# Another order for the stage between attention and feed-forward, with the next image's first six score units inside it

## The chip, the cores and the metric

The kernel runs on one core of a Trainium2 chip. Its time is the device time of one launch in microseconds; the median of three runs stands for the kernel. The profile is of one execution more.
## The reference

For each of 8 images, x of 4096 tokens by 192 channels, two layers are computed in fp32:

```
q, k, v = x @ w_q, x @ w_k, x @ w_v            # 24 columns each
x1  = x + gamma * (softmax(q k^T) @ v) @ w_o   # 4096 x 4096 scores, not scaled
xn  = layernorm(x1) * norm_w + norm_b
g   = mean over channels of xn
d   = argmax of a small network on the mean absolute gradients of g   # 1 of 4 scan orders
h   = gelu(conv3(scan_d(xn) @ fc1^T + fc1_b))  # 384 channels, three taps along the sequence
out = x1 + h @ fc2^T + fc2_b
```

The scan order d is known only when the whole of x1 of the image is. The softmax subtracts each query's maximum, which is found from a first pass over the scores.

## The kernel before

An image goes through three stages, `attention`, `turn` and `feed_forward`. A loop on each engine runs them for images b = 0 to 6; image 7 stands behind the loop, and `turn(None, 0)` in front of it prepares image 0. Each engine has its own program in a fixed, hand-written order; semaphores alone tie them together (PE, DVE, ACT and POOL do their work strictly in the order written). An image has NCH = 8 chunks of 512 tokens. PSUM is one tensor `PS` of 8 banks of 512 fp32 columns.

**Attention** (b) goes over 8 query chunks: 32 key tiles each of scores (L932), exponential (L459), and sums by values in bank 6 (L904), with the maximum pass of later queries between them (L851, reduced by DVE in L573). The output of chunk j (L875, from `PVS`, into bank 7), the addition to x (`add_layer0`), the statistics (`token_statistics`), the normalisation (`normalise`) and the transposition of the normalised x (`transpose_xn`, `copy_xnt`) lie inside the attention of chunk j + 1. What is left of the last chunk falls to the turn.

**The turn** (b, n = b + 1) does two things. For image n it makes q, k and v, chunk by chunk: PE transposes x of a chunk into two banks (`transpose_x`, L817: banks 0 and 1 for even chunks, 2 and 3 for odd), ACT copies the one bank and DVE the other to `XTC` (L386, L549), PE multiplies by the weights (`project`, L828, banks 4 and 5), ACT takes the high parts of q, k and v out (`high_parts`, three copies), DVE the low parts (`low_parts`, L555 and L557), PE transposes v (`v_by_key`, L838, bank 6) and DVE copies it (`copy_v`, L563 and L564). For image b it finishes the last chunk and finds the direction: output projection in two halves, addition, statistics on POOL (L328 to L352), normalisation, two transpositions, three small matmuls (L982, L983, L987) and two chains of tiny DVE operations (`direction_scores`, `choose_direction`). PE reads the direction from SBUF with `value_load` (L1009) and branches on it in `hidden`.

**Feed-forward** (b, n) computes per chunk `hidden` (L1027, banks 5, 4, 3), the taps on ACT and DVE (L492, L721, L728), GELU (L498) and `project_out` (L1056, banks 6 and 7). The next image's first 24 score units (AHEAD; a unit is one query tile by 1024 keys, two matmuls in two banks, and one DVE maximum of 1.2 us) are spread over it. Units 0 to 5 need only the first two chunks of keys: PE does 0 and 1 ahead of `hidden(0)`, 2 and 3 between `hidden(0)` and `hidden(1)`, 4 and 5 behind `hidden(1)`, in bank pairs 0, 2, 0, 6, 0, 6; units 6 to 23 come in the loop behind it, all in banks 0 and 1. For image 0, all 24 units follow the first turn.

SP's queue carries loads of x (`load_x`, one per chunk, from chunk 2 on each behind the transposition of two chunks before), the copies of q and k parts between partitions (`copy_parts`), the query tiles (`first_tiles`, `first_window`) and the stores.

## Time and profile before

| what | value |
|---|---|
| median of 3 runs | 2871.74 us (2870.63 to 2872.43) |
| the profiled execution's own time | 2867.23 us |
| its span, first to last instruction | 2865.3 us |
| mean granted clock | 0.961 |
| busy: PE, DVE, ACT, POOL | 93%, 67%, 67%, 14% of the span |
| PE idle behind "issue", L1027 (all `hidden`) | 19.8 us |
| PE waiting for DVE X (L738), L1056 | 26.9 us |

The times in the table's first rows are of whole launches. "Busy" is the share of the span in which an engine has an instruction under way; a high share of PE does not mean full speed, since its matmuls take longer at the lower clock. The span falls into a start (to 87 us), seven rounds of some 350 us, and the last image. In the first round the turn lies between 301 and 340 us, the feed-forward behind it to 434 us.

### The profile page before, as it was taken

The page shows a single profiled execution, that of the slowest core. Times are in us where ns is not written, and L with a number is a line of the kernel's source. Part 1 is how long each engine was busy: PE and PEld are TensorE (multiplying, and loading weights), DVE is VectorE, ACT ScalarE, POOL GpSimd, SP SyncE. Part 2 cuts the span into 40 slices and gives each one's busy share as a digit, 9 for nine tenths or more (in the row PEclk, how much of TensorE's full clock was granted, in tenths as well). Part 3 has the DMA queues.
Part 4 walks back from the last instruction along what each step waited for, and adds up shares of the span by engine and source line. Part 5 has one row for each costly group of instructions (what it writes and reads, how often), then busy time and mean ns, then how long its engine had stood idle before and what let it go on. Part 6 is the DMA issues. An engine that isn't in the chain of part 4 may idle for free. (4 is left out here: it accounts for less than half of the span.)

```text
span 2865.3 us, 47980 instructions
## 1 busy us (share of the span) xinstructions
PE 2671.6 (93%) x12668; PEld 1497.5 (52%) x12668; DVE 1923.4 (67%) x3021; ACT 1920.5 (67%) x3324; POOL 407.4 (14%) x1356
## 2 busy tenths in 40 slices
PE   6999899998999988999889998999999999999978
PEld 3454465544655456554565545655456554555536
DVE  5786486755777467784767846787376873777725
ACT  3577656785577855777557775577755777567755
POOL 0022100221012200122001220012200222002220
PEclk8899999999999999999999999999999999999989
DMA  3000311012100021001210011100211002110001
GB/s 97 23 26 15 85 37 32 26 31 69 48 27 21 29 74 44 26 23 43 58 45 26 26 53 49 46 21 25 73 35 42 26 18 76 32 42 27 22 6 44
DMA packets 140966, 112.31 MB, mean 39 GB/s; under 512 B 9546, under 2 KB 135466, under 8 KB 140810
## 3 DMA queue, kind: packets, MB, share of 16 engines
q1 hardware_dynamic: 140810, 110.35, 13.4%
q8 instruction: 83, 1.36, 0.2%
q14 instruction: 73, 0.60, 0.1%
HBM read 51.60 MB, written 25.17 MB: 27 GB/s over the span
## 5 line engine op out<-in xcount | busy, mean ns | idle before, releaser
L573 DVE TENSOR_REDUCE MP<-PS 128x1 f32<-128x1024 f32 (+1 forms) x1024 | 1219.1, 1220 | 439.7 <-PE PS L851 439.6
L459 ACT ACTIVATE PE_<-PS 128x512 f32<-128x512 f32 x2048 | 1107.4, 596 | 384.6 <-PE PS L932 377.0
L932 PE MATMUL PS<-QA,KA 128*128 (+1 forms) x2048 | 733.4, 439 | 24.1 <-ACT PE_ L459 17.2
L851 PE MATMUL PS<-KA,QC 128*128 128x512 f32 (+1 forms) x2048 | 671.3, 434 | 15.4 <-issue 12.6
L932 PEld LDWEIGHTS PS<-QA,KA 128*128 128x128 f32 x2048 | 349.2, 190 | 566.4 <-ACT PE_ L459 489.8
L904 PE MATMUL PS<-PE_,V 128*32 128x512 f32 x4096 | 547.3, 606 | 0.2
L851 PEld LDWEIGHTS PS<-KA,QC 128*128 128x128 f32 x2048 | 385.2, 196 | 127.8 <-issue 44.8
L1027 PE MATMUL PS<-XNT,W 96*128 (+1 forms) x768 | 362.9, 625 | 19.8 <-issue 19.8
L328 POOL TENSOR_TENSOR TMP<-ST 128x4 f32<-128x4 f32 x192 | 36.1, 205 | 2042.3 <-DVE ST L607 2042.3
L1056 PE MATMUL PS<-W,T 128*128 128x192 f32 x1536 | 284.0, 339 | 39.3 <-DVE X L738 26.9
L1056 PEld LDWEIGHTS PS<-W,T 128*128 128x128 f32 x1536 | 265.3, 198 | 63.2 <-ACT T L498 55.1
L1027 PEld LDWEIGHTS PS<-XNT,W 96*128 96x128 f32 x768 | 150.3, 200 | 198.9 <-issue 194.3
L492 ACT ACTIVATE T<-HB,CB,CW 128x512 f32<-128x512 f32 x192 | 142.5, 806 | 105.7 <-PE PS L1056 105.0
L484 ACT ACTIVATE HB<-PS,FB 128x512 f32<-128x512 f32 x192 | 123.1, 680 | 115.8 <-PE PS L1027 115.8
L904 PEld LDWEIGHTS PS<-PE_,V 128*32 128x32 f32 x4096 | 80.6, 108 | 150.6 <-issue 119.0
L415 ACT ACTIVATE XN<-X,nmr,rstd 128x192 f32 (+1 forms) x256 | 139.0, 549 | 27.3 <-POOL nmr L346 26.8
L358 POOL TENSOR_TENSOR X<-X,B 128x768 f32 x64 | 116.4, 1818 | 246.3 <-ACT XN L415 246.3
L721 DVE SCALAR_TENSOR_TENSOR T<-HB,CW,T 128x512 f32<-128x512 f32 x192 | 132.7, 748 | 26.1 <-ACT T L492 26.1
L328 POOL TENSOR_TENSOR TMP<-TMP,CST 128x4 f32<-128x4 f32 x448 | 137.6, 318 | 15.0
L728 DVE SCALAR_TENSOR_TENSOR T<-HB,CW,T 128x512 f32<-128x512 f32 x192 | 132.9, 748 | 6.3 <-DVE HB L715 4.2
L828 PE MATMUL PS<-XTC,WQKV 96*96 96x512 f32 x256 | 124.4, 608 | 9.9 <-DVE XTC L549 9.3
L549 DVE COPY XTC<-PS 96x512 f32<-96x512 f32 x64 | 43.5, 679 | 126.5 <-PE PS L817 122.7
(89 smaller groups left out, 1662.8 us busy)
## 6 DMA issues: line engine op xcount, KB each, us to landing
XL<-in_x SPq DMA_DIRECT2D x64, 384.0 KB, 3.6
XR<-in_x SPq DMA_DIRECT2D x64, 384.0 KB, 3.3
out_x<-X SPq DMA_DIRECT2D x64, 384.0 KB, 2.6
QC<-QA SPq DMA_DIRECT2D x208, 64.0 KB, 1.8
QA<-QA SPq DMA_DIRECT2D x64, 128.0 KB, 2.4
KA<-KA SPq DMA_DIRECT2D x64, 128.0 KB, 2.4
QC<-QA SPq DMA_DIRECT2D x8, 384.0 KB, 2.9
W<-in_fc SPq DMA_DIRECT2D x2, 288.0 KB
```

Of the source, the lines that this page charges most:

```text
L328: pool.tensor_tensor(out, x, y, how).then_inc(pool_step, 1)
L415: nc.scalar.activation(XN[:, t, :, 0:HC], X1[:, bass.ds(j * TC + t, 1), :].rearrange("p a (k c) -> p (a k) c", k=2), ACT.Identity, bias=nm ...
L459: nc.scalar.activation(PE_[:, t % PS_SLOTS, :], PS[:, score_bank(j, t), :], ACT.Exp).then_inc(exp_done, 1)
L492: ins = nc.scalar.activation(T[:, s, m, :], HB[:, s, m, 1:CH + 1], ACT.Identity, bias=CB[:, m:m + 1], scale=CW[:, m, 1:2])
L573: nc.vector.tensor_reduce(where, PS[:, bank:bank + 2, :], AX.XY, ALU.max).then_inc(max_done, 1)
L721: ins = nc.vector.scalar_tensor_tensor(T[:, s, m, :], HB[:, s, m, 0:CH], CW[:, m, 0:1], T[:, s, m, :], ALU.mult, ALU.add)
L728: ins = nc.vector.scalar_tensor_tensor(T[:, s, m, :], HB[:, s, m, 2:CH + 2], CW[:, m, 2:3], T[:, s, m, :], ALU.mult, ALU.add)
L851: ins = nc.tensor.matmul(PS[:, bank + h, :], QC[:, slot * P:(slot + 1) * P], keys, start=True, stop=True)
L904: ins = nc.tensor.matmul(PS[g * G:(g + 1) * G, 6, :], V[:, t, :], PE_[:, t % PS_SLOTS, :], start=(q == 0), stop=(q == NQ - 1))
L932: nc.tensor.matmul(PS[:, score_bank(j, t), :], KA[:, t * P:(t + 1) * P], QA[:, bass.ds(j * CH, CH)], start=True, stop=True).then_inc(s2_do ...
L1027: ins = nc.tensor.matmul(place(m), W1[:, k, m * P:(m + 1) * P], view(k), start=(k == 0), stop=(k == 1))
L1056: ins = nc.tensor.matmul(PS[:, 6 + h, t * C:(t + 1) * C], T[:, s, m, (2 * h + t) * P:(2 * h + t + 1) * P], W2[:, m, :], start=(m == 0), st ...
```

## The change

- `transpose_x` writes every chunk into banks 0 and 1, and one ACT copy of 1024 columns takes both to `XTC`; DVE copies no transposed x any more. A chunk's transposition waits for the copy of the chunk before. One semaphore, `xtc_ready`, stands where two did.
- Both halves of the last chunk's output projection come right behind the first transposition, one in bank 7 and one in bank 6, and DVE does both additions and both statistics first of all in the turn. `RS` has a place for each half.
- Normalisation is at chunks 2 and 3 of the turn (it was 3 and 4), the gradient products at 3 and 4 (5 and 6), the two transpositions of normalised x behind them at 5 and 6 (they were at 4 and at the end), `direction_scores` and `choose_direction` at 4 and 5 (6 and 7).
- Units 0 to 5 of image n are in the turn: 0, 1, 2 at chunks 5, 6, 7, unit 3 ahead of the last `v_by_key`, 4 and 5 at the end; all in banks 2 and 3, each behind the maximum of the one before. The direction is read ahead of units 4 and 5.
- For image 0 the first turn holds units 0 to 5 as well.
- SP issues `first_window` one store earlier.

PE at the end of the turn and the head of the feed-forward. Before (L828 `project` of chunk 7, L838 `v_by_key` of chunks 6 and then 7, L890 transposition of normalised x, L851 units, L1009 the load of the direction):

```order
L828 MATMUL PS<-XTC,WQKV 96x512 x2
L838 MATMUL PS<-ident,VT 128x32 x4
L890 MATMUL PS<-ident,XN 96x128 x4
L999 ISA
L845 ISA
L851 MATMUL PS<-KA,QC 128x512 x2
L845 REGISTER_ALU
L851 MATMUL PS<-KA,QC 128x512 x2
L838 MATMUL PS<-ident,VT 128x32 x4
L1007 ISA
L1009 TENSOR_LOAD DI
L1009 ISA x2
```

Now, from behind `v_by_key` of chunk 6 on (L838 is now a unit, L825 `v_by_key` of chunk 7, L998 the load of the direction):

```order
L832 REGISTER_ALU
L838 MATMUL PS<-KA,QC 128x512 x2
L832 REGISTER_ALU
L838 MATMUL PS<-KA,QC 128x512 x2
L825 MATMUL PS<-ident,VT 128x32 x4
L996 ISA
L998 TENSOR_LOAD DI
L998 ISA x2
L832 REGISTER_ALU
L838 MATMUL PS<-KA,QC 128x512 x2
L832 REGISTER_ALU
L838 MATMUL PS<-KA,QC 128x512 x2
```

Four units (2, 3, 4, 5) stand there now where there were two, the last transposition of normalised x has moved up, and the load stands ahead of the last two units instead of directly ahead of `hidden(0)`.

DVE at the head of the turn. Before (L549 copies transposed x, L555 and L557 are low parts, L589 to L595 the addition of one half, L607 its statistics):

```order
L549 COPY XTC<-PS 96x512
L547 REGISTER_ALU
L548 REGISTER_ALU
L549 COPY XTC<-PS 96x512
L555 TENSOR_TENSOR QA<-PS,QA 32x512
L557 SCALAR_TENSOR_TENSOR KA<-PS,ident,KA 32x512
L587 REGISTER_ALU
L589 RECIPROCAL RS<-PS 128x2
L593 TENSOR_TENSOR GY<-PS,RS 128x2
L595 SCALAR_TENSOR_TENSOR X<-PS,RS,XR 128x192 x2
L607 BN_STATS ST<-X 128x6 x2
L547 REGISTER_ALU
```

Now (L579 to L585 are an addition, L597 the statistics, L545 and L547 the low parts):

```order
L577 REGISTER_ALU
L579 RECIPROCAL RS<-PS 128x2
L583 TENSOR_TENSOR GY<-PS,RS 128x2
L585 SCALAR_TENSOR_TENSOR X<-PS,RS,XR 128x192 x2
L577 REGISTER_ALU
L579 RECIPROCAL RS<-PS 128x2
L583 TENSOR_TENSOR GY<-PS,RS 128x2
L585 SCALAR_TENSOR_TENSOR X<-PS,RS,XR 128x192 x2
L597 BN_STATS ST<-X 128x6 x4
L544 ISA
L545 TENSOR_TENSOR QA<-PS,QA 32x512
L547 SCALAR_TENSOR_TENSOR KA<-PS,ident,KA 32x512
```

All of the last chunk's DVE work now precedes the first low parts; before, its two halves were behind the low parts of chunks 0 and 1.

```diff
+U_FROM = 5
+U_LATE = NCH - U_FROM
...
         def ahead_bank(quarter, k):
-            return (0, 2, 0, 6, 0, 6)[k] if isinstance(quarter, int) and quarter == 0 else 0
+            return 2 if isinstance(quarter, int) and quarter == 0 else 0
...
-                with sp.Fori(0, NCH - 2) as c:
+                with sp.Fori(0, NCH - 3) as c:
                     store(b, c)
                 first_window(b + 1)
-                store(b, NCH - 2)
-                store(b, NCH - 1)
+                for c in range(NCH - 3, NCH):
+                    store(b, c)
...
                 act.wait_ge(proj_done, n * NCH + (c + 1))
-                nc.scalar.activation(XTC[:, c % 2, 0, :], PS[0:HC, 2 * (c % 2), :], ACT.Copy).then_inc(xtc_a, 1)
+                nc.scalar.activation(XTC[:, c % 2, :, :], PS[0:HC, 0:2, :], ACT.Copy).then_inc(xtc_ready, 1)
...
                     if n is not None:
                         if c < NCH - 1:
                             copy_xt(n, c + 1)
-                    if b is not None and c == 4:
-                        for t in range(TC // 2, TC):
-                            normalise(b, NCH - 1, t)
-                    if n is not None:
                         high_parts(n, c)
                     if b is not None:
-                        if c == 3:
-                            for t in range(TC // 2):
+                        if c in (2, 3):
+                            for t in range(2 * (c - 2), 2 * (c - 1)):
                                 normalise(b, NCH - 1, t)
-                        if c == 4:
-                            copy_xnt(b, NCH - 1, 0)
-                if b is not None:
-                    copy_xnt(b, NCH - 1, 1)
+                        if c in (5, 6):
+                            copy_xnt(b, NCH - 1, c - 5)
             def maximum_row(b, j):
...
                     dve.wait_ge(stored, b * (16 * NCH) + 16)
                 dve.wait_ge(o_done, n + (h + 3))
-                ov = PS[:, 7, 0:2 * OX].rearrange("p (t c) -> p t c", c=OX)
-                nc.vector.reciprocal(RS[:, :], ov[:, :, C]).then_inc(rs_ready, 1)
+                ov = PS[:, bank, 0:2 * OX].rearrange("p (t c) -> p t c", c=OX)
+                nc.vector.reciprocal(RS[:, h, :], ov[:, :, C]).then_inc(rs_ready, 1)
                 dve.wait_ge(rs_ready, n + (h + 1))
                 if h == 0:
                     dve.wait_ge(gs_ready, b * NCH + j + 1)
...
                 nc.vector.tensor_copy(DI[:, :], DF[:, :]).then_inc(dir_ready, 1)
             def turn(b, n):
+                if b is not None:
+                    add_layer0(b, NCH - 1, 0)
+                    add_layer0(b, NCH - 1, 1, 6)
+                    token_statistics(b, NCH - 1, 0)
+                    token_statistics(b, NCH - 1, 1)
+                for c in range(NCH):
+                    if n is not None and c >= 1:
+                        low_parts(n, c - 1)
+                        copy_v(n, c - 1)
+                    if b is not None:
+                        if c == 2:
+                            gradient_input(b)
+                        if c == 3:
+                            gradient_sums(b)
+                        if c == 4:
+                            direction_scores(b)
+                        if c == 5:
+                            choose_direction(b)
+                    if c >= U_FROM:
+                        ahead(n, 0, (c - U_FROM,))
+                ahead(n, 0, (U_LATE,))
                 if n is not None:
-                    copy_xt(n, 0)
-                for c in range(NCH):
-                    if n is not None:
-                        if c < NCH - 1:
-                            copy_xt(n, c + 1)
-                    if b is not None and c == 6:
-                        direction_scores(b)
-                    if b is not None and c == 7:
-                        choose_direction(b)
-                    if n is not None:
-                        low_parts(n, c)
-                        if c >= 1:
-                            copy_v(n, c - 1)
-                    if b is not None:
-                        if c in (0, 1):
-                            add_layer0(b, NCH - 1, c)
-                            token_statistics(b, NCH - 1, c)
-                        if c == 4:
-                            gradient_input(b)
-                        if c == 5:
-                            gradient_sums(b)
-                if n is not None:
+                    low_parts(n, NCH - 1)
                     copy_v(n, NCH - 1)
+                ahead(n, 0, range(U_LATE + 1, FIRST))
             def halos(b, c, s):
...
                     for k in range(2):
-                        ins = nc.tensor.transpose(PS[0:HC, 2 * u + k, t * P:(t + 1) * P],
+                        ins = nc.tensor.transpose(PS[0:HC, k, t * P:(t + 1) * P],
                                                   XL[:, u, t, k * HC:(k + 1) * HC], ident[:, :])
                 ins.then_inc(xt_done, 1)
...
                 u = c % 2
                 pe.wait_ge(low_done, n * NCH + (c + 1))
-                pe.wait_ge(xtc_a, n * NCH + (c + 3))
-                pe.wait_ge(xtc_v, n * NCH + (c + 3))
+                pe.wait_ge(xtc_ready, n * NCH + (c + 3))
...
                     scores_for_max(n, quarter * FIRST + k, k, quarter, ahead_bank(quarter, k),
-                                   1 if isinstance(quarter, int) and quarter == 0 else 2)
+                                   2)
             def maximum_row(b, j):
...
+            def output_projection(b, j, h, bank=7):
                 if h == 0:
                     pe.wait_ge(pvs_ready, b * NCH + j + 2)
                     pe.wait_ge(xnt_a, b * (2 * NCH) + j * 2)
-                pe.wait_ge(x1_ready, b * (2 * NCH) + j * 2 + (h + 2))
+                if h == 0 or bank == 7:
+                    pe.wait_ge(x1_ready, b * (2 * NCH) + j * 2 + (h + 2))
                 for t in range(2):
-                    ins = nc.tensor.matmul(PS[:, 7, t * OX:(t + 1) * OX], PVS[:, (2 * h + t) * P:(2 * h + t + 1) * P],
+                    ins = nc.tensor.matmul(PS[:, bank, t * OX:(t + 1) * OX], PVS[:, (2 * h + t) * P:(2 * h + t + 1) * P],
                                            WO[:, :], start=True, stop=True)
                 ins.then_inc(o_done, 1)
...
             def turn(b, n):
                 if n is not None:
                     transpose_x(n, 0)
+                if b is not None:
+                    output_projection(b, NCH - 1, 0)
+                    output_projection(b, NCH - 1, 1, 6)
                 for c in range(NCH):
                     if n is not None:
                         if c < NCH - 1:
                             transpose_x(n, c + 1)
                         project(n, c)
                         if c >= 1:
+                            if b is not None and c == 1:
+
+                                pe.wait_ge(x1_ready, b * (2 * NCH) + 2 * NCH + 2)
+                                carry(pe)
                             v_by_key(n, c - 1)
                     if b is not None:
-                        if c in (0, 1):
-                            output_projection(b, NCH - 1, c)
-                        if c == 4:
-                            transpose_xn(b, NCH - 1, 0)
-                        if c == 5:
+                        if c == 3:
                             pe.wait_ge(g_ready, b + 1)
-                            pe.wait_ge(xnt_a, b * (2 * NCH) + 2 * NCH - 1)
                             nc.tensor.matmul(PS[:, 7, 0:NT], wdiff[:, :], GG[:, :], start=True, stop=True)
                             nc.tensor.matmul(PS[:, 7, NT:2 * NT], swap[:, :], GG[:, :],
                                              start=True, stop=True).then_inc(diff_done, 1)
-                        if c == 6:
+                        if c == 4:
                             pe.wait_ge(sa_ready, b + 1)
                             nc.tensor.matmul(PS[:, 7, 0:2], mean_w[:, :], SA[:, :], start=True, stop=True).then_inc(mean_done, 1)
+                        if c == 5:
+
+                            pe.wait_ge(scores_taken, b + 1)
+                            transpose_xn(b, NCH - 1, 0)
+                        if c == 6:
+                            transpose_xn(b, NCH - 1, 1)
+                    if n is not None and c >= U_FROM:
+                        if c == U_FROM:
+
+                            pe.wait_ge(parts_copied[0], n * 64 + 64)
+                            pe.wait_ge(first_loaded, n * 16 + 16)
+                            carry(pe)
+                        scores_ahead(n, 0, (c - U_FROM,))
+                if n is not None:
+                    scores_ahead(n, 0, (U_LATE,))
+                    v_by_key(n, NCH - 1)
+                direction = None
                 if b is not None:
-
-                    pe.wait_ge(scores_taken, b + 1)
-                    transpose_xn(b, NCH - 1, 1)
-
-            def feed_forward(b, n):
+                    pe.wait_ge(dir_ready, b * 2 + 2)
+                    carry(pe)
+                    direction = pe.value_load(DI[0:1, 0:1], min_val=0, max_val=15)
                 if n is not None:
-
-                    pe.wait_ge(xtc_a, n * NCH + (NCH + 2))
-                    pe.wait_ge(xtc_v, n * NCH + (NCH + 2))
-                    pe.wait_ge(parts_copied[0], n * 64 + 64)
-                    pe.wait_ge(first_loaded, n * 16 + 16)
-                    scores_ahead(n, 0, (0, 1))
-                    v_by_key(n, NCH - 1)
+                    scores_ahead(n, 0, range(U_LATE + 1, FIRST))
+                return direction
+
+            def feed_forward(b, n, direction):
+                if n is not None:
                     pe.wait_ge(low_done, n * NCH + (NCH + 2))
                     pe.wait_ge(v_ready, n * NCH + (NCH + 1))
                 pe.wait_ge(xnt_a, b * (2 * NCH) + 2 * NCH)
...
-                                pe.wait_ge(max_done, n * PAIRS + (2 + 2))
+                                pe.wait_ge(max_done, n * PAIRS + (FIRST + 2))
                             if apart:
...
                             ahead(*between[h])
                 hidden(0)
-                ahead(0, (2, 3))
                 hidden(1)
-                ahead(0, (4, 5))
...
                 project_out(NCH - 1, 1)
             turn(None, 0)
-            v_by_key(0, NCH - 1)
-            pe.wait_ge(xtc_a, NCH + 2)
-            pe.wait_ge(xtc_v, NCH + 2)
-            pe.wait_ge(first_loaded, 16)
-            for unit in range(AHEAD):
+            for unit in range(FIRST, AHEAD):
                 if unit % FIRST == 0:
                     pe.wait_ge(parts_copied[unit // FIRST], 64)
                 scores_for_max(0, unit, unit % FIRST, unit // FIRST, 2 * (unit % 2), 1)
             maximum_row(0, 0)
             with pe.Fori(0, B - 1) as b:
                 attention(b)
-                turn(b, b + 1)
-                feed_forward(b, b + 1)
+                direction = turn(b, b + 1)
+                feed_forward(b, b + 1, direction)
             attention(B - 1)
-            turn(B - 1, None)
-            feed_forward(B - 1, None)
+            direction = turn(B - 1, None)
```

## Rows read from the trace of the kernel before

**Rows 1.** Windows of the first turn; busy us per engine, granted clock third from the end.

```profile
325.00:330.00 5.00, 4.32 (x26) 2.80 (x26) 3.64 (x12) 3.30 (x7) 0.00 (x0) 1.00 0.14 33
...
335.00:340.00 5.00, 3.07 (x12) 2.03 (x10) 4.08 (x13) 0.59 (x1) 0.00 (x0) 0.50 0.31 70
340.00:345.00 5.00, 4.68 (x6) 2.11 (x7) 0.86 (x1) 0.69 (x1) 0.00 (x0) 0.50 0.17 38
```

**Rows 2.** PE in order of time, first turn: start, length, line, idle before.

```profile
301.09 1.95 PE L817 MATMUL PS<-ident,XL 128*96 128x128 f32 x16
...
309.44 0.93 PE L875 MATMUL PS<-WO,PVS 128*128 128x194 f32 x4 [0.44 <-DVE X L595]
310.21 1.04 PE L817 MATMUL PS<-ident,XL 128*96 128x128 f32 x8
311.08 1.88 PE L828 MATMUL PS<-XTC,WQKV 96*96 96x512 f32 x4
312.89 0.43 PE L838 MATMUL PS<-ident,VT 32*128 32x32 f32 x4
...
340.31 7.85 PE L1027 MATMUL PS<-XNT,W 96*128 96x512 f32 x12 [2.09 <-issue]
```

**Rows 3.** Groups by line: busy us and mean ns of one, then idle before.

```profile
L498 ACT ACTIVATE T<-T 128x1536 f32<-128x1536 f32 x64 | 94.6, 1478 | 35.5 <-DVE T L728 35.3
L386 ACT ACTIVATE XTC<-PS 96x512 f32<-96x512 f32 x64 | 37.9, 592 | 22.9 <-PE PS L817 22.3
L557 DVE SCALAR_TENSOR_TENSOR KA<-PS,ident,KA 32x512 fp32r<-32x512 f32 x64 | 47.4, 741 | 0.9
L555 DVE TENSOR_TENSOR QA<-PS,QA 32x512 fp32r<-32x512 f32 x64 | 43.6, 681 | 62.1 <-ACT KA L394 61.2
L564 DVE COPY V<-PS 128x96 f32<-128x96 f32 x64 | 15.9, 248 | 0.0
```

**Rows 4.** Units and their maxima: at 2.4 GHz, then at 1.2 GHz (start).

```profile
417.01 0.77 PE L851 MATMUL PS<-KA,QC 128*128 x2
417.93 1.23 DVE L573 TENSOR_REDUCE MP<-PS 128x1024 f32 x1 [1.20 <-PE PS L851]
...
53.61 2.07 PE L851 MATMUL PS<-KA,QC 128*128 128x512 f32 x4
...
54.87 2.36 DVE L573 TENSOR_REDUCE MP<-PS 128x1 f32<-128x1024 f32 x2 [0.82 <-PE PS L851]
...
82.98 2.36 DVE L573 TENSOR_REDUCE MP<-PS 128x1 f32<-128x1024 f32 x2 [0.18 <-PE PS L851]
```

**Rows 5.** PE in order of time, head of the first feed-forward.

```profile
347.60 1.50 PE L851 MATMUL PS<-KA,QC 128*128 128x512 f32 x4
348.94 5.31 PE L1027 MATMUL PS<-XNT,W 96*128 96x512 f32 x12
...
361.38 2.22 PE L1056 MATMUL PS<-W,T 128*128 128x192 f32 x12 [0.57 <-ACT T L498]
```

**Rows 6.** The last image's turn, in order of time.

```profile
2754.10 0.17 DVE L589 RECIPROCAL RS<-PS 128x2 f32<-128x2 f32 x1 [16.68 <-PE PS L875]
...
2755.17 1.66 PE L875 MATMUL PS<-WO,PVS 128*128 128x194 f32 x4 [1.21 <-DVE X L595]
2755.25 0.62 DVE L607 BATCH_NORM_STATS2 ST<-X 128x6 f32<-128x192 f32 x2
...
2758.73 0.36 POOL L328 TENSOR_TENSOR TMP<-ST 128x4 f32<-128x4 f32 x2 [9.86 <-DVE ST L607]
...
2763.23 1.86 ACT L415 ACTIVATE XN<-X,nmr,rstd 128x192 f32<-128x192 f32 x4 [10.25 <-POOL nmr L346]
...
2764.22 0.24 DVE L648 TENSOR_SCALAR GG<-GS,nbm 128x32 f32<-128x32 f32 x1 [5.57 <-POOL GS L352]
...
2767.07 0.60 PE L982 MATMUL PS<-GG,wdiff 128*128 128x32 f32 x2 [0.78 <-ACT XNT L405]
...
2774.57 9.72 PE L1027 MATMUL PS<-XNT,W 96*128 96x512 f32 x17 [3.49 <-issue]
```

29 lines of the change are left out of this document (9 added, 20 removed).

## The prediction

> **What bounds the kernel now.** I read the page first: PE is busy nearly all the time, DVE and ACT two thirds of it, so only what shortens PE's row, or takes a stop out of it, counts. Then PE in order of time through one turn [rows 2]. From the first transposition of x (301.09) to `hidden(0)` (340.31) it is 39.2 us; the other six turns look the same within 0.3. In the middle the chunk's round is 0.87 for the transpositions (310.21 to 311.08), 1.81 for the projection (to 312.89) and 0.4 for v, so about 3.1 us times 8 is the floor of PE's own work for q, k and v; the rest is the last chunk's output and short stops. Just ahead of `hidden(0)` PE stops for 2.09, the load of the direction and the branch. Third, the windows [rows 1]: PE is at 2.4 GHz until 330 and at 1.2 GHz from 335 to 345, where it has 3.07 busy of 5 us before and 4.68 after the start of `hidden(0)`. So `hidden(0)` takes 7.85 [rows 2] where `hidden(1)` takes 5.31 [rows 5]. Behind the two hiddens, `project_out` of chunk 0 starts when GELU is done (0.57 of waiting for ACT T) [rows 5]; from there PE runs almost without a stop, so a start of that line that is earlier by some time moves the image by as much.
>
> **The change part by part.**
>
> *One copy in place of two.* Two copies of 512 columns beside each other take 0.59 on ACT and 0.68 on DVE (as L555, the same 512 columns). The 1024-column copy is not in the trace. Bounds: 0.59 (as one of 512) and 1.18 (two in a row). GELU's 1536 columns take 1478 ns and 512 columns 592 [rows 3], 0.87 ns a column, so I take 0.592 + 512 x 0.87 ns = 1.03. ACT's load for a chunk becomes 1.03 + 3 x 0.60 = 2.8 against PE's 3.1: covered. Where ACT also normalises (chunks 2 and 3, two tiles each, four take 1.86 [rows 6]), a chunk costs it 3.8, and PE, which now may not transpose chunk c + 1 before the copy of chunk c, waits. DVE loses 0.68 a chunk, of which nothing was PE's except short waits.
>
> *Schedule of the new turn*, in times of the first turn, with 0.03 us from the end of a matmul to ACT or DVE, 0.15 to a maximum, and 0.14 back to PE. Transposition 0 at 301.1 to 302.2, both output halves behind it (0.77 each, 309.44 to 310.21 [rows 2]) to 303.5; copy 0 to 303.3; transposition 1 at 303.5, projection 0 at 304.4, then rounds of 3.1: projections 1, 2, 3 start at 307.1, 310.2, 313.3. DVE has both additions (1.0 each) and statistics (0.55 each) done at 306.3, since nothing stands ahead of them any more; POOL needs 4.5 to ACT's start (2758.73 to 2763.23 [rows 6]), so the mean and scale are there at 310.9, ahead of their use at 313.9. ACT then has `high_parts` 2, two tiles, copy 4, `high_parts` 3, two tiles, copy 5: 2 x (1.8 + 0.97 + 1.03) = 7.6 from 312.1 to 319.7. The gradient products cost PE 0.46 and 0.25 in their old size and find their inputs ready. PE waits for copies 4 and 5 some 0.6 in all and starts transposition 6 at 319.9. Behind it: projection 5 (320.8), v 4, transposition of normalised x (0.5), unit 0, transposition 7 (324.1), projection 6, v 5, transposition of normalised x, unit 1 (327.7), projection 7 (328.3), v 6, unit 2 at 330.5. The query tiles are there by then: their DMAs hang on the low parts of chunk 1, which end near 312.4 in this schedule, 11 us ahead of unit 0.
>
> *The tail* is now a chain of PE and DVE, because units 2 to 5 share one bank pair. A unit costs 0.92 from its start to its maximum's at 2.4 GHz (417.01 to 417.93) and 1.26 at 1.2 GHz (53.61 to 54.87), the maximum 1.2 [rows 4]. Low parts are 0.68 + 0.74 and the copy of v 0.25 [rows 3]. Behind unit 2 (330.5) DVE does low parts and v of chunk 6 to 331.5, maximum 2 to 332.7; unit 3 332.9, maximum 334.1 to 335.3; unit 4 at 335.4; DVE low parts and v of chunk 7 to 337.1, maximum 4 to 338.3; unit 5 at 338.4, and `hidden(0)` behind it at 339.5. The load of the direction now stands before unit 4, so it hides behind maximum 3, and the branch behind unit 5: of the stop of 2.09 nearly nothing is left, but PE has stops of 1.7, 1.2 and 2 us in front of units 3, 4 and 5. Queued behind these waits are only v 7, the load and `hidden(0)`. So the turn ends 0.8 earlier than 340.3, although it holds four more units; I take 0.7. With the two bounds of the copy it is 0.3 to 1.2, and if the stops in front of the units are each 0.5 longer, minus 0.8.
>
> *Clock.* The tail gives PE 0.7 of work in some 2 us, less than the 3.07 of 5 of now. So I keep `hidden(0)` at 1.2 GHz for as long as now, and cost the clock at nothing.
>
> *Units 2 to 5 out of the feed-forward.* Each pair takes PE 1.34 (347.60 to 348.94 [rows 5]). The first pair stood between `hidden(0)` and `hidden(1)`, and goes for a gain of 1.34. The second stood behind `hidden(1)`, beside ACT's chain (hidden copy, table, tap, table, GELU), which ends with `project_out` at 361.38, 12.44 behind the start of `hidden(1)`. That chain does not get shorter, so the second pair gives 0: PE's wait of 0.57 becomes 1.9. DVE's four maxima there (4.8 us) were beside it too.
>
> *Start.* Now the 24 units begin at 53.6 and the last maximum ends at 85.3 (82.98 + 2.36 [rows 4]): 1.27 a unit. In the new order the single bank pair costs about 1.5 in the first chunks, units 0 and 1 add 1.4, and the serial units 2 to 5 end near 60.7; 18 units x 1.27 = 22.9 more give 83.6. Gain 1.7; with the first transpositions at full clock 3.0. I take 2.3.
>
> *Last image.* No q, k, v cover anything there. The second output half no longer waits for the first addition: additions and statistics end 1.3 earlier (now the four take 2754.10 to 2758.65 with waits between; without them 3.2). Then the gradient product no longer waits for the transposed normalised x: it had its input at 2764.46 and started at 2767.07 [rows 6]. Together 1.3 + 2.6 - 0.2 = 3.7, as the chain behind it to `hidden(0)` (7.5) stays; the two transpositions beside it need until about 2770 and hidden starts at 2770.9.
>
> *The queue of SP.* `first_window` one store earlier waits for the last unit, as now, and its tiles are first used some 15 us later; nothing.
>
> *Sum*: 7 x (0.7 + 1.34) = 14.3, and 2.3 and 3.7: 20.3 us, from 2867.2 of the profiled execution to 2846.9. The median of the runs lies 4.5 above it, so 2871.7 - 20.3 = 2851.4, stated as 2851.
>
> **The rivals.**
>
> A, the clock falls earlier (slower than before). If PE's stops for copies 4 and 5, and the units inside, bring it to 1.2 GHz before transposition 7 (324.1), what PE does from there to unit 2, 7 us at full clock, gets longer by a factor between 1.4 (a unit's 1.26 for 0.92 [rows 4]) and 2: 2.8 to 7 us a turn, taken as 4. Then 7 x (4 - 2.0) - 6 = +8: 2880. Against it: until 330 PE was at full clock with 4.32 busy of 5 [rows 1], and in my schedule the stretch from 320 to 330 is denser. It decides only if the fall comes ahead of transposition 7. The Trainium skill ("TensorE: Matmul & The Clock Gate", the section on a second failure mode, cycling through PSUM banks) says that short idles between groups of matmuls, which a queue of banks causes, make the clock swing. By it, one bank pair for six units speaks for A; rows 1 and 2 show a fall with no stop over 2.09 in that stretch, which agrees with the rule, and no row shows it ahead of 330.
>
> B, the turn gets nothing, or longer. The tail's waits cost more than I read from single rows, or ACT's copy is at its upper bound, or the branch still shows behind unit 5 (up to 2.09). Then the turn gives between 0 and -1.3: 7 x 0.7 + 6 = 11 at its middle, 2861. For it: the whole end hangs on one chain of semaphores.
>
> C, the clock stays up, since the load of the direction no longer stops PE. Then `hidden(0)` takes 5.31 and not 7.85, 2.5 more in each of seven images, and 0.4 in each of the slower units: about 20 us, 2831. Against it: the tail is thinner than now.
>
> D, the change does not do what it says: a unit in the turn waits for the query tiles or for the parts of k. They would have to come 5 us later than now; below 2 in 100.
>
> **How the numbers follow.** What a measurement of this kernel can tell from no change is 0.2%, 5.7 us. Forecast (2844 to 2858): 55%. B: 20%, three quarters of it below 2866. C: 11%. A: 9%. The rest, 5%, is what I don't price. The range 2836 to 2866 holds the forecast, most of B and a part of C. Faster 0.80, same 0.10 (B's end), slower 0.10 (A and a part of the rest).
>
> **What would show it.** In the profile of the changed kernel: a 1024-column copy of 1.03; the turn from first transposition to `hidden(0)` at 38.4; PE waiting for the copy near transpositions 5 and 6 and for maxima ahead of units 3, 4, 5; the idle time ahead of the first `hidden` under 0.5; `hidden(0)` of 7.3 to 7.9 with the half clock around it; `hidden(1)` directly behind it and a wait of 1.9 ahead of the first `project_out`; a last turn of 18 to 19 us. Wrong would be a half clock before 324, a full one at the tail, or a turn over 39.2.

## The result and the profile after

The changed kernel takes 2842.05 us in the median of four runs (2840.85 to 2844.15) against 2871.38 us; the ratio is 0.9898, with a 95% interval of 0.9881 to 0.9916. That is 29.3 us less; 20.3 had been forecast (2851, range 2836 to 2866). The profiled executions differ by 26.4: 2867.23 and 2840.85, spans 2865.3 and 2839.0. The profiled execution lay 4.2 us under the median before and 1.2 under it after, so about 3 of the 29.3 us are in no part of the two profiles.

The page of the kernel after, the busy row and three of the groups by line (L838 is the score units, L1027 `hidden`, L815 the projection):

```profile
span 2839.0 us, 47744 instructions
PE 2663.7 (94%) x12668; PEld 1491.0 (53%) x12668; DVE 1886.9 (66%) x2957; ACT 1949.1 (69%) x3324; POOL 407.4 (14%) x1356
...
L838 PE MATMUL PS<-KA,QC 128*128 128x512 f32 (+1 forms) x2048 | 671.9, 432 | 48.4 <-DVE MP L563 45.3
...
L1027 PE MATMUL PS<-XNT,W 96*128 (+1 forms) x768 | 354.1, 616 | 4.5 <-issue 4.5
...
L815 PE MATMUL PS<-XTC,WQKV 96*96 96x512 f32 x256 | 122.7, 601 | 0.7 <-DVE KA L547 0.3
```

The same groups in the kernel before (L851 the units, L828 the projection):

```profile
L851 PE MATMUL PS<-KA,QC 128*128 128x512 f32 (+1 forms) x2048 | 671.3, 434 | 15.4 <-issue 12.6
...
L828 PE MATMUL PS<-XTC,WQKV 96*96 96x512 f32 x256 | 124.4, 608 | 9.9 <-DVE XTC L549 9.3
```

PE's idle time ahead of `hidden` fell from 19.8 to 4.5 us, that ahead of the projections from 9.9 to 0.7. In their place stands a new one: 48.4 us ahead of the units, nearly all behind DVE's maxima, where it was 15.4. This row is the first hint that the change has a price.

PE in order of time, end of the first turn and head of the feed-forward, kernel after (L815 projection 7, L825 v of chunks 6 and 7, L838 units 2, 3, 4, 5, L1027 the three hiddens, L1056 `project_out`); the counterpart of [rows 2, 5]:

```profile
326.66 1.95 PE L815 MATMUL PS<-XTC,WQKV 96*96 96x512 f32 x4 [0.32 <-DVE KA L547]
328.54 0.43 PE L825 MATMUL PS<-ident,VT 32*128 32x32 f32 x4
328.90 0.73 PE L838 MATMUL PS<-KA,QC 128*128 128x512 f32 x2
331.03 0.74 PE L838 MATMUL PS<-KA,QC 128*128 128x512 f32 x2 [1.39 <-DVE MP L563]
331.70 0.43 PE L825 MATMUL PS<-ident,VT 32*128 32x32 f32 x4
...
333.08 1.22 PE L838 MATMUL PS<-KA,QC 128*128 128x512 f32 x2 [0.95 <-DVE MP L563]
336.04 1.22 PE L838 MATMUL PS<-KA,QC 128*128 128x512 f32 x2 [1.74 <-DVE MP L563]
337.06 17.02 PE L1027 MATMUL PS<-XNT,W 96*128 96x512 f32 x36
353.52 1.02 PE L838 MATMUL PS<-KA,QC 128*128 x2
356.05 2.22 PE L1056 MATMUL PS<-W,T 128*128 128x192 f32 x12 [1.51 <-ACT T L493]
```

The first transposition starts at 299.54, so this turn is 37.5 us (39.2 before); the other six are 37.3 to 37.5. From the start of `hidden(0)` to `project_out` it is 19.0 here and 19.3 to 19.7 in the others, against 21.06 to 21.68.

Windows of the same stretch, kernel after (columns as in [rows 1]):

```profile
325.00:330.00 5.00, 4.32 (x20) 2.06 (x20) 4.85 (x11) 3.67 (x7) 0.00 (x0) 1.00 0.40 92
331.00:337.00 6.00, 3.28 (x10) 1.93 (x11) 4.11 (x6) 0.00 (x0) 0.00 (x0) 0.67 0.21 46
337.00:341.00 4.00, 4.00 (x7) 1.71 (x6) 1.24 (x2) 0.61 (x1) 0.00 (x0) 0.64 0.29 66
341.00:345.00 4.00, 4.00 (x11) 1.80 (x10) 0.00 (x0) 1.91 (x4) 0.00 (x0) 1.00 0.00 0
```

The fall to 1.2 GHz is still there (0.67 and 0.64), but full clock is back by 341, some 4 us after the start of `hidden(0)`. In [rows 1] it was at 0.50 up to 345.

Where the 26.3 us of span came from, read from PE's rows of both kernels:

| part | before | after | gained |
|---|---|---|---|
| start, to the first turn | 301.09 | 299.54 | 1.6 |
| seven turns, first transposition to `hidden(0)` | 39.09 each | 37.34 each | 12.3 |
| seven heads, `hidden(0)` to first `project_out` | 21.29 each | 19.36 each | 13.5 |
| last image, last value sums to `hidden(0)`, and its head | 24.5, 19.8 | 20.5, 20.3 | 3.5 |
| all between (first `project_out` to the next turn: feed-forward loop, attention), same code | 290.6, mean | 291.4, mean | -4.6 |

### The profile page after: what moved, and what is told of

It is laid out like the page before. It is cut to its first block and busy times, and to the rows that moved or that the text cites. A ratio compares the mean times of both kernels' runs of the same rounds, so it can differ in the third digit from the quotient of the medians.

```text
span 2839.0 us, 47744 instructions
## 1 busy us (share of the span) xinstructions
PE 2663.7 (94%) x12668; PEld 1491.0 (53%) x12668; DVE 1886.9 (66%) x2957; ACT 1949.1 (69%) x3324; POOL 407.4 (14%) x1356
## 3 DMA queue, kind: packets, MB, share of 16 engines
q1 hardware_dynamic: 140810, 110.35, 13.7%
## 5 line engine op out<-in xcount | busy, mean ns | idle before, releaser
L838 PE MATMUL PS<-KA,QC 128*128 128x512 f32 (+1 forms) x2048 | 671.9, 432 | 48.4 <-DVE MP L563 45.3
L838 PEld LDWEIGHTS PS<-KA,QC 128*128 128x128 f32 x2048 | 380.5, 195 | 158.3 <-DVE MP L563 74.5
L1027 PE MATMUL PS<-XNT,W 96*128 (+1 forms) x768 | 354.1, 616 | 4.5 <-issue 4.5
L1056 PE MATMUL PS<-W,T 128*128 128x192 f32 x1536 | 284.0, 339 | 45.8 <-DVE X L729 26.9
L1056 PEld LDWEIGHTS PS<-W,T 128*128 128x128 f32 x1536 | 265.4, 198 | 69.5 <-ACT T L493 61.5
L1027 PEld LDWEIGHTS PS<-XNT,W 96*128 96x128 f32 x768 | 149.5, 198 | 186.2 <-issue 183.2
L579 DVE RECIPROCAL RS<-PS 128x2 f32<-128x2 f32 x128 | 20.8, 162 | 278.9 <-PE PS L863 278.9
L479 ACT ACTIVATE HB<-PS,FB 128x512 f32<-128x512 f32 x192 | 122.5, 681 | 120.6 <-PE PS L1027 120.6
L815 PE MATMUL PS<-XTC,WQKV 96*96 96x512 f32 x256 | 122.7, 601 | 0.7 <-DVE KA L547 0.3
```

Source lines behind the costliest of these rows:

```text
L838: ins = nc.tensor.matmul(PS[:, bank + h, :], QC[:, slot * P:(slot + 1) * P], keys, start=True, stop=True)
L1027: ins = nc.tensor.matmul(place(m), W1[:, k, m * P:(m + 1) * P], view(k), start=(k == 0), stop=(k == 1))
L1056: ins = nc.tensor.matmul(PS[:, 6 + h, t * C:(t + 1) * C], T[:, s, m, (2 * h + t) * P:(2 * h + t + 1) * P], W2[:, m, :], start=(m == 0), st ...
```

## Experiments

Each kernel was timed against the kernel before on the same chip; the ratios and intervals are to that. "Turn", "head" and "between" are mean times of one image as in the table above (with the range where the turns differ by more than 1 us), read from the one profiled execution; there are seven turns and heads and six stretches between. PE's code between is the same in all of them, so a difference there is not work that the edit moved.

| kernel | us | ratio (95%) | turn | head | between |
|---|---|---|---|---|---|
| kernel before | 2871.38 | 1 | 39.1 | 21.3 | 290.6 |
| changed kernel | 2842.05 | 0.9898 (0.9881 to 0.9916) | 37.3 | 19.4 | 291.4 |
| e1, units 2 to 5 back in the feed-forward | 2821.85 | 0.9827 (0.9811 to 0.9843) | 33.3 | 21.0 | 290.8 |
| e2, two copies | 2852.08 | 0.9931 (0.9914 to 0.9948) | 39.6 (39.3 to 40.6) | 19.9 | 289.6 |
| e3, both | 2841.85 | 0.9896 (0.9877 to 0.9916) | 35.5 (35.2 to 36.8) | 21.3 | 291.2 |
| e4, direction read last | 2852.48 | 0.9939 (0.9923 to 0.9956) | 38.0 | 20.7 | 290.5 |
| e9, e3 with direction read last | 2846.36 | 0.9919 (0.9902 to 0.9936) | 36.3 | 21.1 | 290.6 |
| e10, kernel before with the wide copy | 2874.57 | 1.0011 (1.0001 to 1.0020) | 39.6 | 20.9 | 291.5 |
| e5, two bank pairs | 2824.85 | 0.9841 (0.9824 to 0.9857) | 34.8 | 20.9 | 289.7 |
| e6, fillers | 2826.45 | 0.9841 (0.9823 to 0.9859) | 36.9 | 17.7 | 290.9 |
| e8, e1 with `hidden(0)` ahead of the last v | 2780.29 | 0.9684 (0.9666 to 0.9702) | 29.2 | 19.3 | 290.2 |

**e1: units 2 to 5 out of the turn.** In the changed kernel, for the seven turns inside the loop (PE's part of the edit; DVE takes the maxima in the new places; units 2 and 3, and 4 and 5, go to bank pairs 0 and 6):

```diff
-                if n is not None:
+                if n is not None and b is None:
                     scores_ahead(n, 0, (U_LATE,))
                     v_by_key(n, NCH - 1)
...
                     direction = pe.value_load(DI[0:1, 0:1], min_val=0, max_val=15)
+                if n is not None and b is not None:
+                    v_by_key(n, NCH - 1)
...
                 hidden(0)
+                moved((2, 3))
                 hidden(1)
+                moved((4, 5))
```

> Changed kernel (2842.05 us) with units 2 to 5 put back between and behind hidden(0) and hidden(1) for the seven turns (bank pairs 0 and 6, as in the kernel before); units 0 and 1 stay in the turn, the direction is read ahead of the last transposition of v. Theory 1: the four serial units are what holds the turn's end (in the trace of the changed kernel PE stops 1.4, 0.95 and 1.7 us ahead of units 3, 4 and 5). Without them hidden(0) starts once the last copy of v is done, 4.3 us earlier, so a turn of about 33 us instead of 37.3; the feed-forward's head gets 1.8 longer (hidden(0) to project_out some 21 instead of 19.3). Net -2.5 us for each of seven images: about 2825 us. Theory 2: having the units inside the turn is what made the changed kernel faster (they fill PE's stops); then taking them out costs their 4 x 0.75 us in each image, about +15 us: 2857.

It is 2821.85: the four units inside the turn cost 20 us, and taking them out gives it. The turn is 33.3, the head 21.0; 7 x (4.1 - 1.7) = 17 of it are these two. Theory 2 is out. PE of the second image's turn in this kernel (L824 projection 7, L834 v, L1038 hiddens, L847 units):

```profile
674.31 1.95 PE L824 MATMUL PS<-XTC,WQKV 96*96 96x512 f32 x4
676.19 0.43 PE L834 MATMUL PS<-ident,VT 32*128 32x32 f32 x4
678.23 0.49 PE L834 MATMUL PS<-ident,VT 32*128 32x32 f32 x4 [1.60 <-ACT KA L395]
680.71 7.63 PE L1038 MATMUL PS<-XNT,W 96*128 96x512 f32 x12 [1.99 <-issue]
687.78 1.50 PE L847 MATMUL PS<-KA,QC 128*128 128x512 f32 x4
689.11 5.31 PE L1038 MATMUL PS<-XNT,W 96*128 96x512 f32 x12
```

Two stops are left, 1.60 for the high parts of chunk 7 and 1.99 ahead of `hidden(0)`. The second is called "issue", but DVE's last copy of v ends at 679.9 (its row is 679.66, 0.25 long), and `hidden(0)` waits for it: 1.2 of the 1.99 are that wait, and `hidden(0)` starts 0.8 behind its end.

**e2: two copies instead of the wide one.** DVE copies bank 1 again, ACT bank 0, all chunks through these banks:

```diff
-                nc.scalar.activation(XTC[:, c % 2, :, :], PS[0:HC, 0:2, :], ACT.Copy).then_inc(xtc_ready, 1)
+                nc.scalar.activation(XTC[:, c % 2, 0, :], PS[0:HC, 0, :], ACT.Copy).then_inc(xtc_ready, 1)
...
                 for c in range(NCH):
+                    if n is not None and c < NCH - 1:
+                        copy_xt(n, c + 1)
                     if n is not None and c >= 1:
                         low_parts(n, c - 1)
```

> Changed kernel with the transposed x copied in two halves again (ACT bank 0, DVE bank 1), still through one bank pair for all chunks. Theory 1: the wide copy costs nothing, since PE waits for it only 0.7 us in a turn and ACT has slack; with two copies PE's turn stays at 37.3 within 0.5 us, the time within 4 us of 2842. Theory 2: the wide copy took load from DVE, which is on the path of the low parts and of the maxima at the turn's end; then two copies cost 0.68 us for each chunk in which DVE is late, 1 to 3 us a turn: 2850 to 2862.

10 us more: theory 2, at its lower end. PE of the third image's turn in e2 (L827 projection 7, L850 units):

```profile
1025.74 0.73 PE L850 MATMUL PS<-KA,QC 128*128 128x512 f32 x2 [0.31 <-DVE MP L569]
1027.99 1.93 PE L827 MATMUL PS<-XTC,WQKV 96*96 96x512 f32 x4 [1.52 <-DVE KA L553]
```

Projection 7 waits 1.52 us for the low parts of chunk 5 (0.32 in the changed kernel), and unit 1 for maximum 0. In this part of the turn DVE also has the choice of the direction and the first maxima, and one copy more makes it late: the wait of 1.5 stands in all seven turns. The turn is 2.3 us longer and the head 0.6, 20 us in seven images. That the whole kernel shows only 10 is due to the stretch between, whose six times add up to 10.7 us less in e2's profile than in the changed kernel's.

**e3: both.** 

> Both together: units 2 to 5 back in the feed-forward and two copies. What is left of the change is the early output of the last chunk, the other places of normalisation and direction, the reading of the direction ahead of the last v, and the start. Theory 1: same as e1_units_back within 4 us, about 2826. Theory 2 (units and wide copy carry the gain): near the kernel before less start and last image (about 2 + 4 us), 2865.

2841.85, so neither of the theories: I had expected e1's time. Against e1 the wide copy is worth 20 us here, by whole times; in turns and heads it is 2.6 us an image, 18 in all, which is about what e2 showed with the units inside. The same wait ahead of projection 7 is in its rows (1.52 behind DVE KA); the turn is 2.3 us longer than e1's in the mean, 2.0 in most images. In the same way the four units cost 2.7 us an image in turns and heads with two copies (e2 against e3) and 2.4 with the wide copy (e1).

**e4: the direction read behind units 4 and 5.**

```diff
-                    direction = pe.value_load(DI[0:1, 0:1], min_val=0, max_val=15)
                 if n is not None:
                     scores_ahead(n, 0, range(U_LATE + 1, FIRST))
+                if b is not None:
+                    pe.wait_ge(dir_ready, b * 2 + 2)
+                    carry(pe)
+                    direction = pe.value_load(DI[0:1, 0:1], min_val=0, max_val=15)
```

> Changed kernel with the direction read behind units 4 and 5, directly ahead of hidden(0). Theory 1: reading and branching stop PE as in the kernel before (2.0 us there, 0.1 now), partly beside the drain of unit 5: hidden(0) 1.0 to 1.6 us later in each of seven images, 2849 to 2853. Theory 2: the position of the load is worth nothing, since PE would wait for maximum 5 or the last v anyway: 2842.

10.4 us more: theory 1 by the time, though `hidden(0)` is only 0.7 us later and not 1.0 to 1.6. The third turn's end in e4 (L838 unit 5, L1029 `hidden`):

```profile
1031.17 1.22 PE L838 MATMUL PS<-KA,QC 128*128 128x512 f32 x2 [1.73 <-DVE MP L563]
1032.74 19.11 PE L1029 MATMUL PS<-XNT,W 96*128 96x512 f32 x36 [0.35 <-issue]
```

From unit 5 to `hidden(0)` it is 1.57 against 1.02 (336.04 to 337.06). That is the smaller part, 0.7 us of the turn; the head is 1.3 us longer, and full clock comes back later: the last window at half clock lies 44 us behind the first transposition in most images, where it was 40 to 41. The two make 14 us in seven images; the stretch between gives 5 back in this profile.

**e9: e3 with the direction read last.** 

> The kernel of e3_order_only (2841.85 us) with the direction read behind the last v and its copy, directly ahead of hidden(0), as in the kernel before. What is left of the change is the early output, normalisation and direction, and the start. Theory 1 (the reading and branch cost a stop of their own in front of hidden(0)): 0.5 to 1.4 us per image more than e3_order_only, 2846 to 2852. Theory 2 (the stop is the same wherever the load stands, because it is the branch and not the load that costs it; e1_units_back still shows 2 us of it): 2842.

2846.36, 4.5 more than e3 by the medians and at the lower edge of theory 1; the intervals of the two ratios overlap, and the two profiled spans are within 0.4 us (2838.7 and 2839.1), so this alone does not show a cost. The turn is 0.8 longer in the mean (36.3 to 35.5), the head 0.2 shorter. The stop ahead of `hidden(0)` is 2.99 where e3 had 1.90.

**e10: the wide copy alone, in the kernel before.** ACT copies banks 0 and 1, DVE nothing, the order is the old one.

> The kernel before (2871.4 us) with the wide copy alone: all chunks of transposed x through banks 0 and 1, one ACT copy of 1024 columns, no DVE copy; order of everything else as before. Theory 1 (DVE's queue makes PE late in the turn, the wide copy frees 0.68 us of it per chunk; it was worth 10 us between e2_two_copies and the changed kernel, and 20 us between e3_order_only and e1_units_back): the turn gets 1.5 to 3 us shorter, 2850 to 2861. Theory 2 (it pays only in the new order, where DVE has the additions and the maxima in one piece; in the old order PE is held by the single bank pair instead): turn the same or longer, 2866 to 2880.

Theory 2: 1.0011, no gain; the turn is 0.5 us longer, the head 0.35 shorter, and the first turn starts 2.6 us later. PE of the second turn in e10 (L805 transpositions, L825 v):

```profile
655.26 1.08 PE L805 MATMUL PS<-ident,XL 128*96 128x128 f32 x8
657.53 1.08 PE L805 MATMUL PS<-ident,XL 128*96 128x128 f32 x8 [1.19 <-ACT XTC L385]
...
676.56 0.64 PE L877 MATMUL PS<-ident,XN 128*96 128x128 f32 x4 [1.07 <-ACT XN L414]
...
688.76 0.41 PE L825 MATMUL PS<-ident,VT 32*128 32x32 f32 x4 [2.21 <-issue]
```

What DVE gives, ACT and the one bank pair take: 1.19 at the second transposition, where in the new order the output projection fills the place, and 1.07 at the normalised x (0.39 before). The edit changes the copy and the bank pair at once, so the two are not priced apart; this account is read from the rows.

**e5: two bank pairs for the serial units.**

```diff
-            return 2 if isinstance(quarter, int) and quarter == 0 else 0
+            return (2, 2, 2, 0, 2, 0)[k] if isinstance(quarter, int) and quarter == 0 else 0
...
-                                   2)
+                                   1 if isinstance(quarter, int) and quarter == 0 and k >= U_LATE else 2)
```

The second pair of lines lets units 3, 4 and 5 wait for the maximum before the last instead of the last.

> Changed kernel with units 3 and 5 in banks 0 and 1 (free by then), units 2 and 4 in 2 and 3, so that a unit no longer waits for the maximum just before it; nothing else. Theory 1 (the single bank pair is what makes the tail a chain: 1.4 + 0.95 + 1.7 us of stops): unit 3 follows unit 2, unit 4 waits for maximum 2, unit 5 for maximum 3, and hidden(0) for the copy of the last v; hidden(0) some 2.5 to 3 us earlier in each of seven images, perhaps with less time at half clock: 2815 to 2825. Theory 2 (DVE itself is the bound of the tail, with four maxima of 1.2 us and the last low parts): the low parts of chunk 7 stay behind maximum 3, and hidden(0), which waits for them, gains under 1 us: 2835 to 2842.

2824.85 and a turn 2.5 shorter, as theory 1 has it. The head is 1.5 longer, since the half clock stayed where it was in time (to 41 us behind the first transposition) and now covers more of `hidden(0)`. So the edit gains 1.0 us an image, 7 in all; another 10 of the 17 us lie in the stretch between, whose code it does not touch. The number came out as theory 1 forecast in part by that luck.

**e6: fillers in the stops.**

```diff
+                def fill(count):
+                    if b is not None and n is not None:
+                        for _ in range(count):
+                            nc.tensor.matmul(PS[:, 7, :], QC[:, 0:P], KA[:, 0:CH], start=True, stop=True)
...
+                if b is not None and n is not None:
+                    pe.wait_ge(xnt_a, b * (2 * NCH) + 2 * NCH)
+                    carry(pe)
+                fill(3)
                 if n is not None:
                     scores_ahead(n, 0, (U_LATE,))
...
+                    fill(2)
+                    scores_ahead(n, 0, (U_LATE + 1,))
+                    fill(4)
+                    scores_ahead(n, 0, range(U_LATE + 2, FIRST))
```

> Changed kernel with 3, 2 and 4 matmuls of 512 columns into the unused bank 7 in PE's stops ahead of units 3, 4 and 5 (0.25 to 0.35 us each at full clock); their results are read by nobody. Theory 1 (stops at the turn's end are what brings the half clock to hidden(0)): the granted clock stays at full over the tail, hidden(0) runs in 5.2 us instead of 6.8, and the time is 1.5 to 2 us less for each of seven images: 2828 to 2832, if the fillers fit in the stops. Theory 2 (the half clock comes from the thin stretch as such and not from these stops, or the fillers delay the units): the half clock stays, the time is 2842 to 2850.

2826.45, theory 1. `fill(3)` stands ahead of unit 3, `fill(2)` ahead of unit 4, `fill(4)` ahead of unit 5. PE of the second turn's end in e6 (L994 the fillers ahead of unit 5, L838 unit 5, L1039 hiddens):

```profile
678.49 1.09 PE L994 MATMUL PS<-KA,QC 128*128 128x512 f32 x4
680.87 0.73 PE L838 MATMUL PS<-KA,QC 128*128 128x512 f32 x2 [1.29 <-DVE MP L563]
681.49 15.71 PE L1039 MATMUL PS<-XNT,W 96*128 96x512 f32 x36
```

Windows of the same stretch, columns as in [rows 1]:

```profile
675.00:681.00 6.00, 3.78 (x16) 2.10 (x16) 4.90 (x7) 0.26 (x1) 0.00 (x0) 1.00 0.10 24
681.00:687.00 6.00, 6.00 (x15) 2.74 (x16) 1.24 (x2) 1.44 (x3) 0.00 (x0) 1.00 0.30 69
```

The clock never leaves 1.00 at the turn's end in any of the seven images, and all seven heads are 17.7. So 1.7 us a head, 12 us in all, were what the half clock still cost the changed kernel, and the useless work in PE's stops buys them. The turn gets 0.4 shorter, as units 3 to 5 run at full clock.

**e8: `hidden(0)` ahead of the last v.** From e1:

```diff
-            return 3 + (M1 - 1 - m)
+            return 3 + m
...
+                            if n is not None and isinstance(c, int) and c == 0 and hidden_bank(m) > 3:
+                                pe.wait_ge(low_done, n * NCH + (NCH + hidden_bank(m) - 3))
...
                 hidden(0)
+                if n is not None:
+                    v_by_key(n, NCH - 1)
+                moved((2,))
+                if n is not None:
+                    pe.wait_ge(v_ready, n * NCH + (NCH + 1))
+                moved((3,))
                 hidden(1)
```

> The kernel of e1_units_back (2821.85 us) with hidden(0) ahead of the last transposition of v: its three parts go to banks 3, 4, 5 in this order, so that only the last of them waits for the low parts of chunk 7, and the wait for the last copy of v stands ahead of unit 3. Theory 1 (what is left of the turn's end is the chain projection 7, high parts, low parts, v, branch, with PE idle 3.6 us in it): hidden(0) starts at 29.1 us after the first transposition instead of 33.2, and with no stop ahead of it at full clock, which takes 1.5 to 2 us more off; 6 us for each of seven images: about 2780. Theory 2 (ACT's chain from high parts to GELU sets the start of the first project_out): most of it is lost in front of project_out, 2805 to 2820.

2780.29 us, as theory 1 forecast, against 2872.07 for the kernel before on the same chip, 91.8 us less. PE of the second turn's end (L824 projection 7, L834 v 6 and v 7, L1034 hiddens, L847 units, L1063 `project_out`):

```profile
666.47 1.95 PE L824 MATMUL PS<-XTC,WQKV 96*96 96x512 f32 x4
668.36 0.43 PE L834 MATMUL PS<-ident,VT 32*128 32x32 f32 x4
668.74 5.41 PE L1034 MATMUL PS<-XNT,W 96*128 96x512 f32 x12
674.08 0.43 PE L834 MATMUL PS<-ident,VT 32*128 32x32 f32 x4
674.44 1.29 PE L847 MATMUL PS<-KA,QC 128*128 128x512 f32 x4
675.57 5.37 PE L1034 MATMUL PS<-XNT,W 96*128 96x512 f32 x12
...
688.06 2.22 PE L1063 MATMUL PS<-W,T 128*128 128x192 f32 x12 [0.57 <-ACT T L493]
```

A window of it, columns as in [rows 1]:

```profile
670.00:676.00 6.00, 6.00 (x19) 2.73 (x18) 2.55 (x6) 3.40 (x6) 0.00 (x0) 1.00 0.41 93
```

There is no stop between projection 7 and `project_out`'s 0.57, and no half clock: 29.2 and 19.3 us.

## Why the prediction was right, and where not

The sign, the place and the size within the range came out: -29.3 against -20.3. The sum did so in part by luck. In spans the turns gave 12.3 us for 7 x 0.7 = 4.9 and the heads 13.5 for 7 x 1.34 = 9.4, 11.5 more than forecast; start and last image gave 5.1 for 6.0, and code that did not change took 4.6 back. Step by step:

- *The wide copy*: 1.03 us forecast, 1.020 measured (L387, 64 of them). That ACT covers it is right; PE's wait near transposition 6 was 0.40. What I said of DVE is wrong for the new order: "DVE loses 0.68 a chunk, of which nothing was PE's except short waits". It is worth 2.9 us an image in turn and head in this order (e2) and 2.6 without the late units (e3 against e1), and nothing in the old order (e10).
- *The schedule to unit 2*: it came out within 0.5 us at each step (unit 2 at 29.4 us behind the first transposition, forecast and measured).
- *The tail*: forecast 38.4 for the turn, measured 37.3. The step that failed is the size of the units: I priced all of them at half clock (1.26 to the maximum). Unit 3 ran at full clock (0.74), in the first image unit 4 was the first at 1.22, and `hidden(0)` stood 1.02 behind unit 5 instead of 1.1. The waits ahead of units 3, 4, 5 were 1.39, 0.95, 1.74 for the 1.7, 1.2 and 2 forecast.
- *The clock*, costed at nothing: this step failed. The time at half clock around the turn's end fell from 10.2 to 13.7 us (6.8 in one image) to 6.8 (10.2 in one). In most images the clock falls 33 to 34 us behind the first transposition where it fell at 30, and is back at 40 to 41 where it was 43 to 44. The clock did not stay up as in rival C, but a part of C came true: with the direction read last again (e4) the time at half clock is 10.2 to 13.7 us. In the first image the first of `hidden(0)`'s outputs is taken 3.3 us after its start and the third at 6.8 (ACT's rows below), where the third was 7.9 behind before; 7.3 to 7.9 had been forecast. e6 prices what remained.
- *Units 2 to 5 out of the feed-forward*: 1.34 and 0. The head gained 1.9; 1.1 of it in the first image is the clock, 0.9 the pair. The term of 1.34 was too large: the start-to-start time of a pair held 0.4 of overlap with the hidden ahead, as three hiddens in a row give one output each 1.72 us and not 1.58. That the second pair gives nothing is right: `project_out` waits 1.51 where I said 1.9.
- *Start* 2.3: measured 1.6. *Last image* 3.7: measured 4.0 to `hidden(0)`, less 0.45 for a longer half clock in its head; the last turn is 18.3 us, where 18 to 19 was forecast.
- *What I did not have*: the part of the program that did not change lost 4.6 us (below).

ACT's rows of the kernel after on which this rests (L387 the wide copy; L479 takes a part of `hidden` out of PSUM, three of `hidden(0)`, the last of `hidden(1)`):

```profile
300.74 1.02 ACT L387 ACTIVATE XTC<-PS 96x1024 f32<-96x1024 f32 x1 [0.46 <-PE PS L805]
...
340.38 0.69 ACT L479 ACTIVATE HB<-PS,FB 128x512 f32<-128x512 f32 x1 [9.95 <-PE PS L1027]
342.10 0.69 ACT L479 ACTIVATE HB<-PS,FB 128x512 f32<-128x512 f32 x1 [1.03 <-PE PS L1027]
343.82 0.69 ACT L479 ACTIVATE HB<-PS,FB 128x512 f32<-128x512 f32 x1 [1.03 <-PE PS L1027]
...
348.97 0.69 ACT L479 ACTIVATE HB<-PS,FB 128x512 f32<-128x512 f32 x1 [1.03 <-PE PS L1027]
```

The three parts of `hidden(1)` come in 348.97 - 343.82 = 5.15. Before, 6.08 lay between the same two copies, and the difference of 0.93 is the pair:

```profile
348.21 0.69 ACT L484 ACTIVATE HB<-PS,FB 128x512 f32<-128x512 f32 x1 [1.03 <-PE PS L1027]
...
354.29 0.69 ACT L484 ACTIVATE HB<-PS,FB 128x512 f32<-128x512 f32 x1 [1.03 <-PE PS L1027]
```

So the gain of the whole change is put together so, by the medians: early output, normalisation and direction with the new start, 26 us (e9); reading the direction early, 4.5 (e3, its interval overlaps e9's); the wide copy in this order, 20 (e1); and four units at the turn's end, which cost 20. Early output, normalisation and direction were not separated from each other. With the units put in before the wide copy, the units cost 10 by whole times and the copy gives 10 (e2). In turns and heads alone the copy gives 18 and the units cost 17 in the one sequence, 20 and 19 in the other: the sizes hold to some 3 us, and the rest of the difference is the stretch between. My sum let the turn end earlier "although it holds four more units"; it should have asked what the turn would be without them.

Rival A did not come: no half clock ahead of transposition 7. The Trainium skill's "TensorE: Matmul & The Clock Gate" (the section on a second failure mode) tells of short idles between groups of matmuls that make the clock swing. The trace agrees at the turn's end: PE stopped 1.39, 0.95 and 1.74 us ahead of units 3, 4 and 5 and the clock fell, and in e6, with fillers in these stops, it stayed at 1.00. The stops here are waits for maxima on one bank pair; with two pairs (e5) the stops in the second turn are 0.47, 0.79 and 1.58 us, and the clock still falls.

## What to carry to other kernels

Work that is moved into a stage's stops is only free if it does not need the engine that makes the stops: here each unit put a maximum of 1.2 us on DVE, in series with the low parts, for 0.7 us of PE's work. Before counting an item as hidden, work out the stage's end without it. At a place where PE must wait, look for the consumer that needs the least: the first two parts of `hidden(0)` needed only banks 3 and 4 and no v, and going first it took the wait, the half clock and the branch's stop with it.

## What the runs showed of the hardware that I had not expected

Attention's last chunk, whose code is unchanged, has two lengths. In the kernel before the clock was at full through it in five of seven images; in the kernel after in two. Windows ahead of the turn, the first and the second image of the kernel after:

```profile
291.00:297.00 6.00, 4.24 (x23) 2.07 (x23) 0.00 (x0) 5.28 (x13) 1.82 (x1) 1.00 0.00 0
639.00:645.00 6.00, 4.65 (x21) 1.98 (x21) 0.00 (x0) 4.09 (x9) 1.81 (x1) 0.72 0.00 0
```

Where the clock falls (0.72) the chunk takes 1.35 us more: from the third group of value sums to the next turn it is 200.85 us in the images without the fall and 202.2 in those with it, in both kernels. Three falls more are 4.0 of the 4.6 us lost. e8's profile has it in three of seven images, e6's in six.

The start of attention, some 133 us behind the first transposition, is a second such place. The first and the second image of the kernel before:

```profile
434.00:445.00 11.00, 7.65 (x23) 4.60 (x25) 4.60 (x5) 3.75 (x7) 0.00 (x0) 0.69 0.14 41
785.00:796.00 11.00, 8.32 (x31) 4.86 (x30) 5.27 (x6) 5.05 (x10) 0.00 (x0) 0.84 0.16 47
```

With the clock at 0.84 instead of 0.69 the stretch between is 288.5 us and not 290.3. Together the two places make it 288 to 293 us in these runs. What decides either, these runs don't show; it stays open. It means that a gain of a few microseconds of one program over another has to be looked for in the part that was edited, and that parts cannot be compared to less than a microsecond an image where their code is the same.

The other is that useless matmuls in stops of 1 to 2 us made the kernel 16 us faster (e6), with the head of every image at 17.7 us.
